# Filler matmuls at the start and around the V projection, and a scale load with an outer dimension of 16

**Profiler page.** How to read it: one execution, slowest core, us unless ns; L and a number is a source line. 1 busy time by engine, 2 the same in 40 slices (tenths; PEclk the granted TensorE clock), 3 DMA queues, 4 the chain that set the end, 5 groups by cost and what they waited for, 6 DMA issues and landing times.

```text
span 231.3 us, 3971 instructions; the slowest of 8 cores (225.8 to 231.3 us)
## 1 busy us (share of the span) xinstructions
PE 204.9 (89%) x1656; PEld 133.2 (58%) x1656; DVE 167.9 (73%) x214; ACT 108.7 (47%) x110; POOL 46.3 (20%) x27
## 2 busy tenths in 40 slices
PE   8386867899959990899999999999999999999994
PEld 2162213222312320469888778877877787788772
DVE  7455399987927989985788998888977887461222
ACT  3423738967726772344654456544565355211120
POOL 8300004940069999020000000000000000000000
PEclk9775879999979997699999999999999999999998
DMA  5539134030423240525245566655666544000002
GB/s 135 170 92 195 45 94 46 2 137 7 114 70 88 79 129 0 128 49 161 44 94 121 136 139 139 145 145 128 135 132 141 122 108 113 23 3 0 3 0 92
DMA packets 8248, 21.40 MB, mean 93 GB/s; under 512 B 1156, under 2 KB 5124, under 8 KB 8230
## 3 DMA queue, kind: packets, MB, share of 16 engines
q1 hardware_dynamic: 7312, 19.80, 35.4%
q10 hardware_dynamic: 598, 0.43, 1.1%
q0 software_dynamic: 320, 0.92, 1.0%
HBM read 18.22 MB, written 1.32 MB: 84 GB/s over the span
## 4 chain that ended last, share of the span: by engine, by line
PE 77%; DVE 9%; DMA 5%; issue 4%; ACT 2%; SPq 2%; ACTq 1%
PE psum L834 12%; PE psum L836 12%; PE psum L835 12%; PE psum L763 7%; PE psum L850 6%; PE psum L849 6%; PE psum L848 6%; DVE maxima L591 5%; PE psum L701 5%; PE psum L747 5%; PE psum L724 4%; DMA q_stack<-max_rows 3%; DMA mask_all<-mask 2%; SPq L249 1%; ACTq L249 1%
## 5 line engine op out<-in xcount | busy, mean ns | idle before, releaser
L834 PE MATMUL psum<-y_hi,w_ring 128*128 128x256 f16 (+1 forms) x288 | 72.5, 262 | 6.5 <-issue 6.5
L836 PE MATMUL psum<-y_hi,w_ring 128*128 128x256 f16 (+1 forms) x288 | 72.6, 262 | 0.0
L835 PE MATMUL psum<-y_lo,w_ring 128*128 128x256 f16 (+1 forms) x288 | 72.6, 262 | 0.0
L591 DVE TENSOR_REDUCE maxima<-psum 128x1 f32<-128x512 f32 x64 | 42.0, 685 | 15.1 <-PE psum L724 14.3
L580 DVE TENSOR_TENSOR w_ring<-code,scale_in 128x3072 f16<-128x3072 f16 x28 | 47.9, 1753 | 2.8 <-PE psum L850 2.7
L452 ACT ACTIVATE p_exp<-psum,any_scale 128x1024 f32<-128x1024 f32 x32 | 35.5, 1117 | 23.4 <-PE psum L747 23.2
L430 ACT CAST code<-code 128x3072 f16<-128x3072 fp8e4 x14 | 38.4, 2748 | 0.0
L834 PEld LDWEIGHTS psum<-y_hi,w_ring 128*128 128x128 f16 x288 | 28.3, 98 | 10.3 <-issue 7.8
L518 ACT CAST in_hi<-inter 128x512 f16<-128x512 f32 x16 | 9.9, 619 | 47.7 <-DVE inter L667 47.7
L836 PEld LDWEIGHTS psum<-y_hi,w_ring 128*128 128x128 f16 x288 | 28.4, 99 | 2.6
L835 PEld LDWEIGHTS psum<-y_lo,w_ring 128*128 128x128 f16 x288 | 28.3, 98 | 2.6
(11 more groups left out here) (71 smaller groups left out, 180.1 us busy)
## 6 DMA issues: line engine op xcount, KB each, us to landing
scale_in<-scale_halves SPq DMA_DIRECT2D x16, 768.0 KB
nibbles<-packed SPq DMA_DIRECT2D x16, 192.0 KB, 8.5
k_stack<-qk_parts SPq DMA_DIRECT2D x12, 64.0 KB, 2.0
w_ring<-scales SPq DMA_DIRECT2D x1, 768.0 KB, 6.0
scale_halves<-w_ring POOLq DMA_DIRECT2D x1, 768.0 KB, 3.6
x_in<-x SPq DMA_DIRECT2D x2, 256.0 KB, 4.5
w_proj<-w_qkv SPq DMA_DIRECT2D x1, 384.0 KB, 6.3
q_stack<-qk_parts ACTq DMA_DIRECT2D x3, 128.0 KB, 3.8
```

Of the source, the lines that this page charges most:

```text
L591: nc.vector.reduce_max(maxima[:, d % 2, column:column + 1], psum[:, 4 + n % 2, :], AX.X).then_inc(max_red, 1)
L834: nc.tensor.matmul(dst, w_hi, y_hi[:, k, rows], start=(k == 0), stop=False)
L835: nc.tensor.matmul(dst, w_hi, y_lo[:, k, rows], start=False, stop=False)
L836: last = nc.tensor.matmul(dst, w_lo, y_hi[:, k, rows], start=False, stop=(k == TT - 1))
```

**Timings so far.**

| what | before |
|---|---|
| median of 3 runs | 233.24 us (231.91 to 235.75) |
| profiled execution | 233.16 us; span of the slowest core 231.3 us |
| spans of the eight cores | 225.8 to 231.3 us |
| busy: TensorE, VectorE, ScalarE, GpSimd | 204.9, 167.9, 108.7, 46.3 us |
| 9.56 to 14.84 us | TensorE busy 5.28 us, granted clock 0.50, DMA engines busy 0.09 |
| 16.40 to 19.24 us | TensorE idle, DMA engines busy throughout, 176 GB/s |
| 19.24 to 24.54 us | TensorE busy 5.30 us, granted clock 0.50, DMA engines busy 0.62 |
| 56 to 66 us | TensorE busy 7.27 us, granted clock 1.00, DMA engines busy 0.35 |
| 86.68 to 93.19 us | TensorE idle, GpSimd busy 6.33 us |
| 110 to 200 us | TensorE busy 90 of 90 us, granted clock 1.00 |

**Task.**

```python
def reference(x, cond_2048, Wq, Wk, Wv, b, gate_W, gate_scales, up_W, up_scales, down_W, down_scales):
    Q, K, V = (proj(x, W) for W in (Wq, Wk, Wv))          # x: 8 x 256 x 512; [B, 16, 512, 16] each
    att = einsum('bhqd,bhkd->bhqk', Q, K) / 4 + b[0]
    att = softmax(att * m + (1 - m) * -1e30, axis=-1)     # m: the mask of the keys
    y = einsum('bhqk,bhkd->bhqd', att, V)                 # laid out as B x 256 x 512
    # dequant: two 4-bit codes a byte, a table of 16 values, one scale to a block of 32
    Wg, Wu, Wd = dequant(gate_W, gate_scales), dequant(up_W, up_scales), dequant(down_W, down_scales)
    gate, up = einsum('th,nh->tn', y, Wg), einsum('th,nh->tn', y, Wu)   # 512 -> 4096
    return x + einsum('tn,hn->th', gelu_tanh(gate) * up, Wd)            # 4096 -> 512
```

**Modification.** The fillers at the start become 28. The six behind the last q and k projection become two groups of twelve, ahead of and behind the V projection. The load of scales repeats in its outer dimension (16) and takes the 8 rows in the inner one, where it had 8 rows outside and 16 repeats inside; the bytes are the same. Partition p then holds scale row p % 8, and no longer p // 8, so the host permutes the packed weights, the scales, x, the mask and the output to match.

```diff
-WARM = 12
+WARM = 28
-KEEP = 6
+KEEP = 12
...
-                sp.dma_start(scale_in[:, n % 2], scale_dram[n].unsqueeze(1).broadcast_to(
-                    [SCALE_ROWS, P // SCALE_ROWS, 2, COLS])).then_inc(scales_in[n % 2], 16)
+                sp.dma_start(scale_in[:, n % 2], scale_dram[n].unsqueeze(0).broadcast_to(
+                    [P // SCALE_ROWS, SCALE_ROWS, 2, COLS])).then_inc(scales_in[n % 2], 16)
...
             for n in range(3):
                 project_qk(n)
+            for n in range(KEEP):
+                nc.tensor.matmul(psum[0:1, 4, :], one, one.broadcast_to([P, T]), start=True, stop=True)
             pe.wait_ge(proj_lo_s, 2)
             for t in range(TT):
                 project_v(0, t)
+            for n in range(KEEP):
+                last = nc.tensor.matmul(psum[0:1, 4, :], one, one.broadcast_to([P, T]), start=True, stop=True)
+            last.then_inc(warm_mm, 1)
             pe.wait_ge(proj_lo_s, 3)
             for n in range(3, len(qk_steps)):
                 project_qk(n)
-            for n in range(KEEP):
-                last = nc.tensor.matmul(psum[0:1, 4, :], one, one.broadcast_to([P, T]), start=True, stop=True)
-            last.then_inc(warm_mm, 1)
...
-def by_parity(a, axis):
+def by_lane(a, axis):
 
     shape = a.shape
-    a = a.reshape(*shape[:axis], shape[axis] // 256, 128, 2, *shape[axis + 1:])
-    return a.swapaxes(axis + 1, axis + 2).reshape(shape)
+    a = a.reshape(*shape[:axis], shape[axis] // 256, SCALE_ROWS, P // SCALE_ROWS, 2, *shape[axis + 1:])
+    return a.swapaxes(axis + 1, axis + 3).reshape(shape)
...
+def byte_rows(a):
+
+    return a.reshape(-1, SCALE_ROWS, P // SCALE_ROWS, a.shape[1]).swapaxes(1, 2).reshape(a.shape)
```

More of the change, by code:

```diff
@@ L888, in _, with from_lane @@
             down(PAIRS - 1)
-def by_parity(a, axis):
+def by_lane(a, axis):
     shape = a.shape
-    a = a.reshape(*shape[:axis], shape[axis] // 256, 128, 2, *shape[axis + 1:])
-    return a.swapaxes(axis + 1, axis + 2).reshape(shape)
+    a = a.reshape(*shape[:axis], shape[axis] // 256, SCALE_ROWS, P // SCALE_ROWS, 2, *shape[axis + 1:])
+    return a.swapaxes(axis + 1, axis + 3).reshape(shape)
+def from_lane(a, axis):
+    shape = a.shape
+    a = a.reshape(*shape[:axis], shape[axis] // 256, 2, P // SCALE_ROWS, SCALE_ROWS, *shape[axis + 1:])
+    return a.swapaxes(axis + 1, axis + 3).reshape(shape)
+def byte_rows(a):
+    return a.reshape(-1, SCALE_ROWS, P // SCALE_ROWS, a.shape[1]).swapaxes(1, 2).reshape(a.shape)
 def kernel(**inputs):
@@ L915, in in_order @@
         return heads.transpose(order).reshape(C, C)
-    gate_w, up_w = (by_parity(given[f"L0_ffn_{n}_W_packed"], 0).T for n in ("gate", "up"))
-    gate_s, up_s = (by_parity(given[f"L0_ffn_{n}_scales"], 0).T for n in ("gate", "up"))
-    down_w, down_s = (by_parity(given[f"L0_ffn_down_{n}"], 0).T for n in ("W_packed", "scales"))
-    x, mask = by_parity(given["x"], 2), by_parity(given["cond_2048"], 1)
+    gate_w, up_w = (by_lane(given[f"L0_ffn_{n}_W_packed"], 0).T for n in ("gate", "up"))
+    gate_s, up_s = (by_lane(given[f"L0_ffn_{n}_scales"], 0).T for n in ("gate", "up"))
+    down_w, down_s = (by_lane(given[f"L0_ffn_down_{n}"], 0).T for n in ("W_packed", "scales"))
+    x, mask = by_lane(given["x"], 2), by_lane(given["cond_2048"], 1)
     shared = {
@@ L925 @@
                            for n in "qkv"]).transpose(2, 3, 0, 1, 4),
-        "packed": np.ascontiguousarray(pairs(gate_w, up_w, down_w).view(np.uint8)[:, :, ::4]).view(np.uint32),
+        "packed": np.ascontiguousarray(pairs(*(byte_rows(w) for w in (gate_w, up_w, down_w))).view(
+            np.uint8)[:, :, ::4]).view(np.uint32),
         "scales": pairs(gate_s, up_s, down_s).reshape(PAIRS * SCALE_ROWS, COLS),
@@ L938 @@
     r = run_bass_kernel_spmd(nc, arrays, core_ids=list(range(CORES)))
-    got = np.stack([r.results[c]["out"] for c in range(CORES)]).reshape(CORES, C, T // 256, 2, P)
-    return np.ascontiguousarray(got.swapaxes(3, 4)).reshape(CORES, C, T)
+    got = np.stack([r.results[c]["out"] for c in range(CORES)]).reshape(CORES, C, T)
+    return np.ascontiguousarray(from_lane(got, 2))
```

**Predicted.** The prediction took two stretches ahead of the feed-forward to set the time, TensorE's start and the load of scales, with TensorE busy throughout from 105 us: 233.2 - 5 - 4 = 224 us, range 219.5 to 229.0.

**After the run.** Faster: a run takes 2.7% less time than it did.

The changed kernel takes 226.23 us (median, 226.06 to 226.41) against 232.99 us before: a ratio of 0.9725, 95% interval 0.9689 to 0.9762. The profiled execution took 226.34 us; its slowest core's span is 224.5 us, and those of the eight cores lie between 222.0 and 224.5 us, where they had lain between 225.8 and 231.3 us.

The account below looks back on a forecast made before the run.

Parts of the forecast that it names:

- 4 us for the load of scales: First load of scales, before the feed-forward: outer dimension 16 uses all sixteen DMA engines, landing some 4 us sooner.
- 5 us for the start: TensorE's start: maxima start near 20.8 instead of 26.24 us; 5 us of these 5.4 counted, as q/k copies must land.
- GpSimd's chain carries a gain to the end: Ahead of the feed-forward: GpSimd's chain moves by 5 + 4 us, and TensorE, waiting for it, resumes as much earlier.
- 28 fillers warm TensorE in time: At the start: sixteen more fillers, about 0.21 us each, end near 8.9 us; each projection group takes about 2.6 us.
- The case that the prediction feared: Fillers stay at 0.43 us: 28 delay projections 3 us, groups of 12 cost 5 us each; about 239 us; slower: 0.04.
- the second projection group at 18.2 us: TensorE's start: twelve fillers, V projection and twelve more end about 18.2 us; the second group starts there, not at 19.24.

**Why the prediction was right on the load and too high on the start.**

The forecast was 224.0 us, from 4 us for the load of scales and 5 us for the start; 226.23 us were measured. The kernel came out faster mainly because GpSimd has the first load of scales 6.03 us after its issue in the mean of the cores, where that took 9.64: by the share in its middle (0.53, then 1.05) the load kept about eight of sixteen DMA engines busy, and now keeps all of them. The rest comes from TensorE's start, as every core now begins its tiles of maxima at 21.7 to 21.8 us.

**The main cause of the gain is the load of scales, and its term was right: 4 us forecast, 3.8 measured.** With the load's new layout alone the kernel took 229.06 us against 232.87, 3.8 us less. The bytes are the same 768 KB; from issue to GpSimd's first product it was 9.64 us in the mean of the eight cores and became 6.10. The DMA engines were busy 0.44 of their time during the load before and 0.71 after, 0.53 and 1.05 in its middle, where the rate rose from 125 to 246 GB/s. That the cause is the number of rows in the outer dimension, and not the order in which rows are read, was shown by a kernel that kept the new order with an outer dimension of 8: its load took 9.81 us in the mean, at a share of 0.37 (0.51 in the middle), and the kernel 232.21 us. The Trainium skill, page DMA: Bandwidth & Descriptors, Rules for kernel authors, says that an outermost dimension below 16 confines a DMA to at most that many engines; the trace agrees, by shares of 0.51 to 0.53 at 8, with the kernel's small transfers beside the load, and 1.05 at 16.

**That GpSimd's chain carries a gain to the end was right.** TensorE waited 6.51 us for GpSimd ahead of the feed-forward before and 6.24 after, and 138.1 us followed that wait in both; from GpSimd's first product to the feed-forward it is 27.3 to 27.4 us on every core before and after. The release of a move of maxima, 6.33 us on the chain before, earned nothing, since it lies inside that wait.

**That 28 fillers warm TensorE in time was right.** On the slowest core they ran in 7.80 us and ended before the projections could start, and the granted clock was 1.00 on every core from 9.5 to 24 us; on the slowest core both projection groups fell from 5.3 to 2.76 us. On one other core they took 8.95 us and held the projections up by 0.1 us. The case that the prediction feared, 0.43 us for every filler, did not come: 7.80 us are 0.28 us each. Its own terms (233.2 + 3 + 10 - 1.84 - 4) would have come to about 240 us, and not 239.

**The step that failed is the size of the start's term: of 5.4 us by which the tiles of maxima were to start sooner, "I count 5 us of these 5.4" at the end.** The new fillers alone gave 1.6 us (231.25 against 232.87), and 2.8 us on top of the new load (229.06 to 226.23). That 226.23 us still lies within the stated 219.5 to 229.0 is owed to the load's term and to the width of that range. The sum for the start was short by itself: it put the second projection group at 18.2 us, where its own pieces (two of the fillers' groups, one projection group, and the V projection, from 9.56 us) come to about 18.5 at its own prices, an estimate from its 0.43 ns a column, and took until 19.11. Three more things took the rest:

1. The start was read from one core, the slowest, on which the maxima started at 26.24 us. On the eight cores they started at 22.52 to 26.24, 23.64 in the mean, by how much of the projections each core ran at the low clock (the second group took 2.76 to 5.30 us). After the change every core starts them at 21.71 to 21.83 us: 4.5 us sooner on that core, 1.9 in the mean. The metric is the slowest core, and with the fillers alone another core set it, which started its maxima at 21.71 us and whose load took 10.70 us.
2. The group of twelve fillers behind the V projection is a cost. VectorE had the weights of the second projection ready at 16.67 us, and TensorE came to it at 19.11. The prediction summed those fillers as if the projection were not ready before them. Without that group the kernel took 224.23 us, 2.0 us less, and both projection groups still ran at a granted clock of 1.00.
3. Of the 4.5 us at the first maxima on the slowest core, 3.5 were left at the first scores (38.27 to 34.77 us) and 2.6 at the load's issue. Two limits lie side by side there: the mask's load, which took 6.0 to 6.8 us to its use where it had taken 4.2 to 5.4 and beside which the maxima's move came late, and a granted clock that fell to 0.50 on seven of the eight cores while TensorE had gaps between the tiles of maxima. One filler more behind each tile held the clock and gave 226.52 us, but it took time of its own; loading the mask early gave 226.11. Neither was a gain; with the mask early, the two cores that kept their clock issued the load at 49.9 us and the slowest at 51.8. What the two would give together is open, as is why the mask's load became slower, whether by the copies of q beside it or by the eight cores now loading at the same moment.

The two halves alone, 3.8 and 1.6 us, add to 5.4 of the 6.8 us of the whole; the difference is within their intervals. In the mean of the cores' traces they do not fall short: the feed-forward starts 3.3 us sooner by the load alone, 1.8 by the fillers alone and 4.65 by both. The slowest core gains more than that mean, as the last start of the feed-forward lay 3.3 us behind the mean before and 1.2 after.

**What to carry to other kernels.**

When a DMA repeats a few rows over many partitions, try the larger count in the outer dimension (16 in place of 8 here) and read the DMA share in the middle of the transfer: a share that stays near a half (0.53 here, 1.05 after), at a rate far under other stretches, points to engines that stand idle. A filler is free only up to the moment when the next work's operands are ready, so look at the producer's end and not only at the idle time of TensorE (2.0 us lay there). And read a stretch on all cores before counting a gain: what the slowest core loses there is not what the kernel wins, as the next core takes its place.

**What was not expected of the hardware.**

- With the same program, the cores of one execution differ by when the clock falls: before, the granted clock between 15 and 24 us was 0.50 to 1.00 by core, and the spans differed by 5.5 us; with the clock at 1.00 on all cores there, they differ by 2.5 us. The clock is not all of that: with the new fillers alone the spans differ by 3.9 us, with the new load alone by 3.5.
- A TensorE that was held at 1.00 by one filler behind each tile of maxima (3.88 of 4.00 us busy between 28 and 32 us) gained nothing (226.52 against 226.23 us), as a DMA ended the same stretch on some cores and the fillers filled it on the others.
- A load of 256 KB that repeats one row on 128 partitions got slower (4.2 to 5.4 us, then 6.0 to 6.8) when all cores issued it within 0.2 us of each other; whether that is the cause is open. On the slowest core the DMA engines were busy throughout between 28 and 32 us at 90 GB/s, about half of the 204 GB/s between 15 and 21 us.
